# A vision tower's last stage: experts of attention taken partly tile by tile, with other loads in the token mixer and routing values in PSUM

## The edit

In the last stage the experts 0 to 8 are still taken for both tiles; the last seven are then done for tile 0 and after that for tile 1. Tile 0's attention steps stand between the last five products of tile 1, and tile 1's between the first output products, in place of the filler matmuls. The division by the softmax's sum is moved into `rw`, and the residual `h` enters with the first output product. The routing chain keeps its intermediate values in a PSUM bank, and the splits of the activations come ahead of the squares. In the token mixer the output weights become a load group of their own ahead of the others, and the second matrix of the ternary feed-forward, with its norm weights, moves behind the mixer's vectors and residual; eight filler matmuls are added ahead of the mixer's transposes and six taken away at its end, and a VectorE step (`limit_on_dve`) is put behind the norm. The diff is cut to its core; most removed lines stand in the kernel above, and four spaces or more of indentation are left out.

```diff
...
-    w["tok_b"].wait(pe)
+    w["tok_o"].wait(pe)
     w["ident_load"].wait(pe)
+    pe.wait_ge(exp_ready, 2 * TS)
+    keep_clock(nc, ps[:, 3, :], ident, 8)
...
-        if s == TS - 1:
-            ternary.limit_on_dve(dve, ch, ps[:, TOTAL_BANK, :])
+    for s in range(TS):
         dve.wait_ge(std_ready, s + 1)
...
+    ternary.limit_on_dve(dve, ch, ps[:, TOTAL_BANK, :])
...
-self.w["f0"].wait(act)
+self.w[("f0", "f0_proj")[n]].wait(act)
...
+    PAIRED = E - SLOTS
+    order = [(e, s) for e in range(PAIRED) for s in range(TS)] + [(e, s) for s in range(TS) for e in range(PAIRED, E)]
+    last_of = [max(n for n in range(NQ) if order[n][1] == s) for s in range(TS)]
+    bank_of = [n % 7 for n in range(TS * PAIRED)] + [n % 4 for n in range(NQ - TS * PAIRED)] + [0, 1, 2, 3, 0, 1, 2, 3, 4, 5, 6, 0, 1, 2, 3, 4]
...
-    norm.on_pe(pe, [ps[:, T_BANK, :], ps[:, S_BANK, :]], ident, xt_done)
-    keep_clock(nc, ps[:, 0, :], ident, 6)
+    norm.on_pe(pe, [ps[:, T_BANK, :], ps[:, S_BANK, :]], ident, xt_done, fill=3)
+    keep_clock(nc, ps[:, 0, :], ident, 4)
...
+    def wait_bank(i):
+        of_bank = [j for j in range(i) if bank_of[j] == bank_of[i]]
+        if of_bank and of_bank[-1] - NQ in aside:
+            pe.wait_ge(y_scaled, aside.index(of_bank[-1] - NQ) + 1)
+        elif of_bank and of_bank[-1] >= NQ:
+            pe.wait_ge(y_used, NQ + mine.index(of_bank[-1] - NQ) + 1)
+        elif of_bank:
+            pe.wait_ge(y_used, of_bank[-1] + 1)
+    def project(n):
+        e, s = order[n]
         pe.wait_ge(w_low, e + 1)
...
+        wait_bank(n)
...
+    def turn_qk(s):
+        pe.wait_ge(y_used, last_of[s] + 1)
+        for a in range(2):
             last = nc.tensor.transpose(ps[:, T_BANK, a * S + s * P:a * S + (s + 1) * P], acc[:, s, a * HW:(a + 1) * HW], ident[:, :])
...
+        last.then_inc(qkt_done, 1)
+    def scores(s):
+        pe.wait_ge(qkt_ready, s + 1)
+        nc.tensor.matmul(ps[:, S_BANK, off[s]:off[s] + width[s]], qkT[:, 0, s * P:(s + 1) * P], qkT[:, 1, 0:width[s]],
+                         start=True, stop=True).then_inc(sc_done, 1)
+    def turn_weights(s):
+        pe.wait_ge(exp_done, s + 1)
...
+        last.then_inc(pt_done, 1)
+    def values(s):
+        pe.wait_ge(pt_ready, s + 1)
+        for k in range(s + 1):
+            last = nc.tensor.matmul(ps[:, A_BANK, s * P:(s + 1) * P], acc[:, k, 2 * HW:QKV], prT[:, k, s * P:(s + 1) * P],
+                                    start=(k == 0), stop=(k == s))
+        last.then_inc(ao_done, 1)
+    def project_out(n):
         s, e = n // (E // 2), n % (E // 2)
+        pe.wait_ge(ao_ready, s + 1)
         pe.wait_ge(wo_low, e + 1)
...
+        wait_bank(NQ + n)
...
+    pe.wait_ge(x_low, 2)
+    for n in range(last_of[0] + 3):
+        project(n)
+    turn_qk(0)
+    project(27)
+    scores(0)
+    project(28)
+    project(29)
+    turn_weights(0)
+    project(30)
+    values(0)
+    project(31)
+    project_out(0)
+    turn_qk(1)
+    project_out(1)
+    scores(1)
+    project_out(2)
+    project_out(3)
+    turn_weights(1)
+    project_out(4)
+    values(1)
+    for n in range(5, NO):
+        project_out(n)
...
     norm.load_table()
+    ring.f3_wait_qkv(act, 0)
+    nc.scalar.activation(w_parts[0][:, 0, :, :], wqkv(0), ACT.Copy).then_inc(w_high, 1)
     norm.std_on_act(act)
...
     act.wait_ge(norms_var, 1)
     nc.scalar.activation(norms[:, :], norms[:, :], ACT.Sqrt).then_inc(norms_std, 1)
-    act.wait_ge(xt_read, 2)
-    nc.scalar.activation(x_parts[0][:, :, :], xT[:, :, :], ACT.Copy).then_inc(x_high, 1)
+    ring.f3_wait_qkv(act, 1)
+    nc.scalar.activation(w_parts[0][:, 1, :, :], wqkv(1), ACT.Copy).then_inc(w_high, 1)
+    act.wait_ge(xt_done, 1)
+    nc.scalar.activation(x_parts[0][:, 0, :], ps[:, T_BANK, 0:S], ACT.Copy).then_inc(x_high, 1)
+    act.wait_ge(xt_read, 1)
+    nc.scalar.activation(x_parts[0][:, 1, :], ps[:, S_BANK, 0:S], ACT.Copy).then_inc(x_high, 1)
+    act.wait_ge(x_low, 1)
+    nc.scalar.activation(xT[:, 0, :], ps[:, T_BANK, 0:S], ACT.Copy).then_inc(xt_read, 1)
...
-    for e in range(3, SLOTS - 1):
+    for e in range(3, SLOTS):
...
+    def copy_qk(s):
+        act.wait_ge(qkt_done, s + 1)
+        nc.scalar.activation(qkT[:, :, s * P:(s + 1) * P], halves(ps[:, T_BANK, :])[:, :, s * P:(s + 1) * P], ACT.Copy).then_inc(qkt_ready, 1)
+    def exp(s):
+        act.wait_ge(z_ready, s + 1)
         c = slice(off[s], off[s] + width[s])
...
+        nc.scalar.activation(pr[:, c], z[:, c], ACT.Exp, bias=bias[:, s:s + 1], scale=-SCALE, accum_out=psum_of[:, s:s + 1]).then_inc(exp_done, 1)
+    def copy_weights(s):
+        act.wait_ge(pt_done, s + 1)
+        nc.scalar.activation(prT[:, 0:s + 1, s * P:(s + 1) * P], halves(ps[:, PT_BANK, :])[:, 0:s + 1, s * P:(s + 1) * P], ACT.Copy).then_inc(pt_ready, 1)
+    def high_out(s):
+        act.wait_ge(ao_done, s + 1)
+        nc.scalar.activation(ao_parts[0][:, s * P:(s + 1) * P], ps[:, A_BANK, s * P:(s + 1) * P], ACT.Copy).then_inc(ao_high, 1)
+    def scale_aside(i):
+        n = aside[i]
         s, e = n // (E // 2), n % (E // 2)
         act.wait_ge(y_done, NQ + n + 1)
+        act.wait_ge(rw_ready, s + 1)
...
+    copy_qk(0)
+    exp(0)
+    copy_weights(0)
+    high_out(0)
+    copy_qk(1)
+    scale_aside(0)
+    exp(1)
+    scale_aside(1)
+    copy_weights(1)
+    high_out(1)
+    for i in range(2, len(aside)):
+        scale_aside(i)
...
+    def norms_of_experts():
+        dve.wait_ge(norms_done, 1)
+        nc.vector.tensor_scalar(norms[:, :], ps[:, A_BANK, 0:E], 1e-12, None, ALU.add).then_inc(norms_var, 1)
+    in_bank = lambda i: ps[:, A_BANK, 32 * i:32 * i + 32].rearrange("p (s e) -> p s e", s=TS)
+    nc.vector.tensor_copy(in_bank(7), w["f3_index"][:, :].rearrange("p (a e) -> p a e", a=1).broadcast_to([P, TS, E]))
...
+    norm.on_dve(dve, ch, norms_of_experts)
+    dve.wait_ge(norms_std, 1)
+    ch.link(nc.vector.reciprocal(in_bank(6), norms[:, :].rearrange("p (a e) -> p a e", a=1).broadcast_to([P, TS, E])))
+    nc.vector.tensor_tensor(simn[:, :, :], w["f3_sim"][:, :, :], in_bank(6), ALU.mult).then_inc(sim_ready, 1)
     dve.wait_ge(xt_done, 1)
     nc.vector.tensor_copy(xT[:, 1, :], ps[:, S_BANK, 0:S]).then_inc(xt_read, 1)
...
+    for k in range(KD):
+        dve.wait_ge(x_high, k + 1)
+        nc.vector.tensor_tensor(x_parts[1][:, k, :], ps[:, (T_BANK, S_BANK)[k], 0:S], x_parts[0][:, k, :].bitcast(F32), ALU.subtract)\
+            .then_inc(x_low, 1)
...
-    dve.wait_ge(x_high, 1)
-    nc.vector.tensor_tensor(x_parts[1][:, :, :], xT[:, :, :], x_parts[0][:, :, :].bitcast(F32), ALU.subtract).then_inc(x_low, 1)
...
-    ch.link(nc.vector.tensor_tensor(all_(lg), ps[:, A_BANK, 0:TS * E].rearrange("p (s e) -> p s e", s=TS), wide(ssq), ALU.mult))
+    both = nc.vector.scalar_tensor_tensor
+    (lg0, lg, e1, e2, chosen, weighed), one_each = (in_bank(i) for i in range(1, 7)), ps[:, A_BANK, 320:320 + 2 * TS]
+    ch.link(nc.vector.tensor_tensor(lg0, in_bank(0), wide(ssq), ALU.mult))
...
+    ch.link(nc.vector.tensor_tensor(lg, lg0, flat(gates), ALU.subtract))
+    ch.link(nc.vector.tensor_reduce(one_each[:, 0:TS], lg, AX, ALU.max))
+    nc.vector.tensor_reduce(top[:, :], lg, AX, ALU.max)
+    ch.link(nc.vector.tensor_scalar(high[:, :], one_each[:, 0:TS], 0.0, None, ALU.max))
+    both(all_(ex), lg, 0.0, wide(high), ALU.max, ALU.subtract).then_inc(less_max, 1)
+    ch.link(nc.vector.tensor_scalar(none[:, :], one_each[:, 0:TS], 0.0, None, ALU.is_le))
     for n in range(2):
         if n == 1:
...
+            ch.link(both(e1, all_(kept), NEG, lg, ALU.mult, ALU.add))
+            ch.link(nc.vector.tensor_reduce(top[:, :], e1, AX, ALU.max))
+        ch.link(nc.vector.tensor_tensor(e2, (lg, e1)[n], wide(top), ALU.not_equal))
+        ch.link(both(e2, e2, 64.0, flat(w["f3_index"]), ALU.mult, ALU.add))
+        ch.link(nc.vector.tensor_reduce(where[:, :], e2, AX, ALU.min))
+        ch.link(nc.vector.tensor_tensor((all_(kept), e2)[n], in_bank(7), wide(where), ALU.is_equal))
+    ch.link(nc.vector.tensor_tensor(chosen, all_(kept), e2, ALU.add))
+    ch.link(nc.vector.tensor_tensor(all_(kept), chosen, wide(none), ALU.mult))
+    ch.link(both(chosen, lg, 0.0, all_(kept), ALU.is_gt, ALU.add))
     dve.wait_ge(exps_ready, 1)
...
+    ch.link(nc.vector.tensor_tensor(weighed, chosen, all_(ex), ALU.mult))
+    ch.link(nc.vector.tensor_reduce(one_each[:, TS:2 * TS], weighed, AX, ALU.add))
+    ch.link(nc.vector.reciprocal(total[:, :], one_each[:, TS:2 * TS]))
+    ch.link(nc.vector.tensor_tensor(all_(rw), weighed, wide(total), ALU.mult))
+    def add(n):
+        e, s = order[n]
+        same = [m for m in range(n) if order[m][1] == s]
...
+        y = ps[:, bank_of[n], 0:QKV]
+        if not same:
...
         else:
-            dve.wait_ge(y_used, n - TS + 1)
+            dve.wait_ge(y_used, same[-1] + 1)
...
+    def softmax_input(s):
+        dve.wait_ge(sc_done, s + 1)
         c = slice(off[s], off[s] + width[s])
...
```

(127 more changed lines are left out.)

80 lines of the change are left out of this document (6 added, 74 removed).

## What the kernel has to compute

```python
# token mixer: B, F, L, H = 8, 64, 256, 4
ew = jnp.exp(w_bias * local_mask)
ek = jnp.exp(k)
num = jnp.einsum('ts,nsd->ntd', ew, ek * v)
den = jnp.einsum('ts,nsd->ntd', ew, ek)
h = (jax.nn.sigmoid(q) * num / den) @ out_w + out_b + _flatten(x)
h = layernorm(h) * ln_g + ln_b
...
# last block: HID, HD, E, MIN_E = 256, 128, 16, 2
logits = _l2norm(x, -1) @ _l2norm(sim_matrix, 0) - jax.nn.sigmoid(gates)
gated = jax.nn.relu(logits)
mask = gated > 0
_, top_idx = jax.lax.top_k(logits, MIN_E)          # used where no expert is above 0
mask = mask + inactive[:, None] * one_hot(top_idx)
rw = jax.nn.softmax(jnp.where(mask > 0, gated, -jnp.inf), axis=-1)
q = jnp.einsum('btc,ech,bte->bth', x, q_proj, rw)  # k and v likewise
attn = jax.nn.softmax(jnp.where(causal, q @ k.T / sqrt(HD), -jnp.inf), axis=-1)
ao = attn @ v
out = h + jnp.einsum('bth,ehc,bte->btc', ao, o_proj, rw)
```

## Where the time went without the edit

| what | us |
|---|---|
| time before, median of 2 runs | 379.94 (378.25 to 381.63) |
| time of the profiled execution | 361.68 |
| span of its slowest core (core 7) | 359.9 |
| spans of the eight cores | 350.8 to 359.9 |
| TensorE busy in the span | 289.7 |
| VectorE, ScalarE, GpSimd busy | 182.4, 156.3, 77.8 |
| last stage, from its first piece in the chain to the end | 285.85 to 359.9 |
| granted TensorE clock from 285 to 300, 300 to 310, 310 to 320, 320 to 360 | 1.00, 0.77, 0.89, 1.00 |

### Profiler output for the unedited kernel

How to read it: one execution, slowest core, us unless ns; L and a number is a source line. 1 busy time by engine, 2 the same in 40 slices (tenths; PEclk the granted TensorE clock), 3 DMA queues, 4 the chain that set the end, 5 groups by cost and what they waited for, 6 DMA issues and landing times. The chain is left out here.

```text
span 359.9 us, 6102 instructions; the slowest of 8 cores (350.8 to 359.9 us)
## 1 busy us (share of the span) xinstructions
PE 289.7 (81%) x2191; PEld 220.8 (61%) x2191; DVE 182.4 (51%) x506; ACT 156.3 (43%) x322; POOL 77.8 (22%) x78
## 2 busy tenths in 40 slices
PE   7549899789787797859778799959868784999894
PEld 6428677567664486546457554437545484999783
DVE  0815764247565354635546710111676478656357
ACT  2342433357445445534746112234577463452232
POOL 0011990000300003000000000003000065999044
PEclk9857999999999999986999899998899999699999
DMA  7960399522489063784004959989930000000000
GB/s 166 253 179 2 112 348 309 234 70 64 114 263 335 6 204 148 241 309 152 2 2 172 345 181 305 303 228 331 336 149 4 1 2 0 0 0 2 1 2 29
DMA packets 20634, 53.10 MB, mean 148 GB/s; under 512 B 4730, under 2 KB 12731, under 8 KB 17788
## 3 DMA queue, kind: packets, MB, share of 16 engines
q1 hardware_dynamic: 20604, 52.71, 45.3%
HBM read 49.29 MB, written 3.41 MB: 146 GB/s over the span
## 5 line engine op out<-in xcount | busy, mean ns | idle before, releaser
L1853 PE MATMUL f_ps<-f_w,f_x 128*128 128x384 f32 x192 | 36.4, 352 | 7.0 <-DVE f_acc L2017 5.4
L1853 PEld LDWEIGHTS f_ps<-f_w,f_x 128*128 128x128 f32 x192 | 35.9, 201 | 7.4 <-issue 7.4
L2071 POOL TENSOR_TENSOR f_w<-ring,f_w 128x768 fp32r<-128x768 f32 x16 | 28.9, 1837 | 20.1 <-ACT f_w L1902 13.7
L1119 POOL TENSOR_SCALAR a_mask<-half_mask 128x2 f32<-128x2 f32 x2 | 0.6, 316 | 143.7 <-DMA a_a_wupv<-in_a_wupv 101.1
L856 PE MATMUL a_ps<-ident_load_ident,a_z 128*128 128x128 f32 x112 | 21.0, 316 | 13.1 <-ACT a_z L996 12.2
L996 ACT ACTIVATE a_z<-a_z,a_nmax 128x128 f32<-128x128 f32 (+1 forms) x64 | 25.4, 473 | 5.3 <-DVE a_nmax L1076 5.1
L856 PEld LDWEIGHTS a_ps<-ident_load_ident,a_z 128*128 128x128 f32 x112 | 13.3, 155 | 22.3 <-ACT a_z L996 13.1
L576 ACT ACTIVATE a_prT<-a_ps 128x384 f32<-128x384 f32 (+1 forms) x32 | 15.4, 546 | 20.0 <-PE a_ps L476 20.0
L2020 DVE SCALAR_TENSOR_TENSOR f_acc<-f_ps,f_rw,f_acc 128x384 f32<-128x384 f32 x30 | 18.1, 616 | 11.2 <-PE f_ps L1853 11.2
L1076 DVE CUSTOM_DVE_ANT_0 a_z<-a_ps,a_z 128x128 f32<-128x128 f32 (+1 forms) x32 | 9.2, 354 | 12.8 <-DMA a_z<-a_rel 6.6
L181 PE MATMUL f_ps<-ident_load_ident 128*128 128x128 f32 x118 | 15.0, 277 | 0.8 <-PEq L100 0.8
(11 more groups left out here) (395 smaller groups left out, 636.9 us busy)
## 6 DMA issues: line engine op xcount, KB each, us to landing
ring<-in_ring SPq DMA_DIRECT2D x22, 1024.0 KB, 12.0
ring<-in_ring SPq DMA_DIRECT2D x22, 512.0 KB, 12.2
a_rel<-a_rel_out SPq DMA_DIRECT2D x4, 768.0 KB, 7.9
a_z<-a_rel SPq DMA_DIRECT2D x4, 768.0 KB, 6.8
ring<-in_f_wfcT SPq DMA_DIRECT2D x1, 1024.0 KB, 9.5
ring<-in_f_wprojT SPq DMA_DIRECT2D x1, 1024.0 KB, 11.0
a_a_wq<-in_a_wq SPq DMA_DIRECT2D x3, 256.0 KB, 9.7
a_a_wk<-in_a_wk SPq DMA_DIRECT2D x3, 256.0 KB, 9.8
```

Of the source, the lines that this page charges most:

```text
L1853: last = nc.tensor.matmul(ps[:, n % RING, 0:QKV], x_parts[a][:, k, s * P:(s + 1) * P], w_parts[b][:, e % SLOTS, k, :], start=(k + i == 0), ...
L2071: nc.gpsimd.tensor_tensor(w_parts[1][:, e % SLOTS, :, :], wqkv(e), w_parts[0][:, e % SLOTS, :, :].bitcast(F32), ALU.subtract)\
```

## Expected

TensorE was taken to set the last stage's time, except at the entry and the bridge. The terms 4.5 + 4 + 2 - 0.5 + 3 gave 13 us off 379.94: 367 us, range 356 to 373 us.

## Timing with the edit

The kernel now needs 3.4% less time.

The changed kernel takes 363.17 us (median of 11 runs, 360.56 to 366.45); the kernel before, timed beside it, takes 378.2 us (median of 10). The ratio is 0.966 with a 95% interval of 0.957 to 0.975, or 12.8 us of the 378.2; the two medians lie 15.0 us apart.

A forecast was written before the change was run, and what follows sets the result against it.

The forecast's parts named there:

- The entry: Last stage: three routing steps fall from about 1.8 to 0.20 us, saving 4.5 of TensorE's 5.4 us wait.
- The bridge: Last stage, 8.3 us between last expert matmul and output products: attention laid under other products saves about 4 us.
- The stall feared in tile 1's part: Last stage: tile 1's attention steps, with only short output products above them, stall for perhaps 1.5 us.
- A shorter end and earlier splits: Last stage: fewer VectorE sums after the last product, and earlier splits, give 2 us more.
- GpSimd keeps up in tile 0's sweep: Last stage: the first nine experts' head start should cover splits for tile 0's seven products, with 0.5 us lost.
- The feared way to a slower kernel: GpSimd falls behind in tile 0's sweep, TensorE stalls, clock drops: 382 us; chance of slower by over 2%, 0.03.
- The token mixer: Token mixer: one megabyte less ahead of the group's last load saves 3 us of TensorE's 5.6 us wait.
- ScalarE's longer wait for the second ternary matrix: Token mixer: this wait was to keep what the 3 us saving leaves of TensorE's 5.6 us.
- five terms: Savings of 4.5 us entry, 4 bridge, 2 end and splits, 3 mixer, and 0.5 us lost to GpSimd's splits.
- one term with the wrong sign: Last stage: the shorter end and earlier splits, forecast to save 2 us.

## Review

### Why the forecast time was right, and where its steps were not

The main cause of the gain (ratio 0.966, 0.957 to 0.975, or 12.8 us) is the place of the routing values. With the routing chain's values in PSUM, and little else changed, the kernel before fell from 364.16 and 365.46 us to 356.02 us in executions in which every core's granted clock was 0.916 or more, and its last stage from 74.1 to 66.3 us, 7.8 us. Only the place and not the regrouping of the chain changed in the opposite run: with everything changed but these values put back into SBUF, the last stage took 76.2 us in place of 65.3 on the same four cores of one chip. The token mixer with 4.6 us and the interleaved attention with 4.4 us come after it.

The prediction said 367 us, 13 us less, and 363.17 us came, 15 us below the 378.2 of the kernel before timed beside it. Step by step:

**The entry: routing steps fall from 1.8 to 0.20 us, TensorE's wait of 5.4 us goes, 4.5 us.** The mechanism was right, the term too small: this part alone is worth 7.8 us. The step left out what follows a wait. On core 2 the wait is 5.1 us, and TensorE's clock was granted at 0.50, its lower level of 1.2 GHz, from about 299.8 to 306.6 us; the last 150 matmuls took 28.94 us where at 0.174 us each they take 26.1. The wait and this loss of 2.8 us make the difference.

Why the steps waited could be read before the change, in part. Three VectorE steps took 1.8 us, the length of one GpSimd split (1.84 us), and the others of the same kinds 0.20 us. With the values in SBUF under seven back-to-back splits seven steps waited, each for one split, and the reductions among them did not. The Trainium skill, page "SBUF — State Buffer", section "Who interferes with whom", says that VectorE and GpSimd share a pair of SBUF ports as an exclusive lock, which a VectorE step takes part in if it has two SBUF inputs while GpSimd reads SBUF, or if it is a copy or tensor_scalar in a two-port mode, and that tensor_reduce never contends on this chip. By that rule, the trace agrees: tensor_tensor and scalar_tensor_tensor waited 1.5 to 1.79 us, tensor_scalar 1.84 us, tensor_reduce took 0.18 us, and with one operand in PSUM all took 0.15 to 0.20 us.

**The bridge: 8.3 us between the last product and the first output product, of which 4 us are saved.** Right. With both tiles' attention together behind the products the last stage took 70.4 us in place of 66.1 on the same chip: 4.4 us. The stall feared in tile 1's part is there, 1.2 us against 1.5 forecast; under it lies ScalarE, which scales an output product (0.84 us) before it copies the turned weights.

**A shorter end and earlier splits: 2 us more.** This step failed. The change's remaining edits in the last stage cost 2.7 us: the attention over both tiles costs the changed stage 4.4 us, and yet the kernel before with the PSUM values alone, which has that attention too, was only 1.7 us longer there than the changed kernel on the same chip (66.3 and 64.6 us). The earlier rounding of expert 0's weights covers this whole loss. It lets GpSimd split while VectorE writes the normed tokens: those two steps took 1.75 us each in place of 0.41, and with the rounding put back the stage fell from 66.1 to 62.8 us, 3.2 us.

A further loss lies in the products. With the changed entry the 192 matmuls took 34.6 us on the mean of the cores, with the old entry 33.4 us on the same chip. On core 2 of each the granted clock reached 1.00 some 6 us after the norm statistics with the old entry, ahead of the first product, and some 13 us after them with the changed one, over 2 us into the products. The pause in the norm is not what makes this: with the rounding put back TensorE was busy for 9.63 of the 10 us up to and with the first two of the products, its clock was 0.50 all that time, and the 192 matmuls took 35.23 us beside 35.25 with the pause, on the same core and chip. That the five filler matmuls fewer ahead of the transposes make the difference was not tried by itself.

And the end did not get shorter: from the first output product to the end of the span are 16.5 us against 16.2 with the old end, on two chips. The sums that VectorE no longer makes were not the last to wait for. At the end of the changed kernel VectorE waits 1.3 us for GpSimd's sum of the products that ScalarE scaled.

**GpSimd keeps up in tile 0's sweep, 0.5 us lost.** Right: in the changed kernel no product waits for a split weight; all 192 matmuls run in one chain, broken only by tile 0's own attention. The feared way to a slower kernel, 0.7 us lost for each of seven experts, did not come up.

**The token mixer: 3 us.** Right in kind, too small: the residual and vectors landed 4.9 us sooner on core 4, the second stage began at 25.5 us in place of 30.1 on the mean of the cores, and with the mixer alone put back that start was 29.8 us again. The prediction had ScalarE's longer wait for the second ternary matrix keep the rest of TensorE's 5.6 us; on core 4 of the changed kernel ScalarE shows no wait for that load, and TensorE waits 0.9 us for ScalarE's work on the matrix.

So the sum of 13 us held by luck, as three of its five terms were off. The parts measured by themselves, 7.8, 4.4 and 4.6 us, leave -2.8 us of the 14.0 for the rest, which fits the 2.7 us above. An entry and a mixer that were priced too low, by 3.3 and 1.6 us, covered for one term with the wrong sign.

### What to carry to other kernels

Where small VectorE steps last as long as one GpSimd instruction, ask which of them read SBUF twice or run as a plain SBUF to SBUF copy or scalar step; one operand in PSUM took them from 1.8 to 0.20 us here. Price a wait of TensorE with the products behind it, by their mean before and after, and not with its own length alone. When work for GpSimd is started earlier, look at what VectorE does at that moment: here the earlier start cost 3.2 us, and GpSimd then stood idle for 4.2 us after its first splits. Compare the stages of two kernels on one chip: the changed last stage took 64.6 us on one and 66.1 on another.

### What the runs showed of the hardware

- A VectorE step with its operands in SBUF that meets a running GpSimd split waits for all of it, and the next such step waits for the next split, so that seven steps of 0.20 us took 11.9 us beside seven splits at one every 1.79 us. Reductions took 0.18 us at the same time, and steps with an operand in PSUM 0.15 to 0.20 us. GpSimd lost nothing: on core 2 a split took 1.80 to 1.89 us in every kernel.
- After 5.1 us without products TensorE worked for about 5.8 us at a granted clock of 0.50 before it came back to 1.00.
- Busy for 9.63 of 10 us, with fillers, transposes, logits and the first products, TensorE still had a granted clock of 0.50; in the entry of the kernel with only the PSUM values it reached 1.00 some 6 us after the norm statistics.
- On one chip the granted clock of cores 4 to 7 dipped to 0.81 for some ten microseconds in the middle of the products, with TensorE busy throughout: 52 matmuls in 10 us where at 1.00 there are 60. The changed last stage took 66.4 to 67.2 us on these cores and 64.3 to 65.1 on the cores of the two other profiles.
- Cores of the same kernel and execution differed in granted clock between 0.855 and 0.949, and in span between 359.2 and 341.2 us; in the last stage only by 0.4 us. Of the 18.0 us, 15.4 lay between the start of the second stage and that of the last.
